# Constant matmuls in TensorE's waits between the last attention tile and the first expert slot

## The chip, the core and the metric

The kernel runs on one core of a Trainium2 chip. Times are microseconds (us) on the device. A core has five engines with a queue each: TensorE (PE in the profile; its weight loads are PEld), VectorE (DVE), ScalarE (ACT), GpSimd (POOL) and SyncE (SP, which here only issues DMAs). They meet through semaphores. TensorE's clock has two levels here, 1.2 and 2.4 GHz; the profile shows the granted share of it (0.50 and 1.00).

## The reference: what is computed

The input x is 8 x 512 x 1024, the context c has the same shape. Two parts follow each other, each added to x through a tanh gate:

```python
x = x + jnp.tanh(g_xattn[0]) * _L0_xattn_ref(c, c, _layernorm(x), ssm_kernel, D, 8)
x = x + jnp.tanh(g_ffn[0]) * _L0_ffn_ref(_layernorm(x), G, gate_w, up_w, down_w, lora_A, lora_B)

# _L0_xattn_ref: per head (8 channels) the outer product of k and v, a causal convolution
# along the sequence, and a contraction with q
kv = einsum('bhil,bhjl->bijhl', k_, v_)
out = causal_conv(kv, ssm_kernel) + kv * D
out = einsum('bijhl,bhil->bjhl', out, q_)

# _L0_ffn_ref: 4096 tokens, 8 experts, the best two of each token
scores = softmax(einsum('bsh,he->bse', x, G))
value, indices = top_k(scores, 2)
gated = silu(gate_w x) * (up_w x)          # per expert, 128 wide
out = down_w gated * w + lora_B (lora_A x) * w
```

## The kernel before

**Attention (function `attend`).** The work is 32 tiles of 128 rows. For each tile TensorE does 8 convolution steps (two heads' halves, h = 0 and 1, times n = 0 to 3) as products of 288 columns with Toeplitz weights t and u, each product in three parts (lines L637 to L639). Step n writes the PSUM tile Y[n % 2]. VectorE multiplies Y with q into z (L519, L522, L525; it then raises z_done) and reduces z into oT (L536; sum_done). One tile behind, and woven into the convolutions of the next tile, come the small steps of the tile: `transpose_o` (8 matmuls, L695), the residual on VectorE (L550), the second layer norm on ScalarE (L436 to L410), `transpose_n2` (8 matmuls, L705), a split into high and low parts (ScalarE L445, VectorE L560), `project` for the router's logits (8 matmuls, L713), a copy on ScalarE (L453), and `turn` (2 transposes, L720). After the last tile nothing is left to weave them into: TensorE's queue then holds them alone, in the order transpose_o, project and turn of tile 30, transpose_n2, project and turn of tile 31.

**Routing (function `route_tokens`).** It starts in a new block, behind a barrier of all engines. VectorE finds each token's two experts in a chain of small operations, ending in `sums` (L920). TensorE counts tokens per expert (12 matmuls into CNT, L1036 to L1047). VectorE works out slots and rows from it (L929 to L952), GpSimd multiplies four blocks `slot_number` (L1018), and after each block TensorE does 16 matmuls of 72 columns into IDX (L1054). From IDX VectorE takes the token list (L966); GpSimd then gathers the rows of the first four slots from device memory (L826). Meanwhile SP loads the weights of experts 0 and 1 and copies pieces of others (L799 to L813).

**Experts (function `experts_on_slots`).** 71 slots of 128 rows follow. Per slot TensorE transposes the rows (`XU`, 8 matmuls, L1228; for slot k + 1 before the products of slot k), makes the first product (`GU`, 24 matmuls of 272 columns, L1241 to L1243), the second one of the slot before (`DD`, 8 matmuls of 512 columns, L1257 to L1260) and two transposes (L1268, L1269). ScalarE and VectorE split XU into high and low parts between (L1134, L1184). All instructions of an engine are issued in the order in which the code names them; no planner moves them.

Of the kernel before, what the change touches and what calls it, by code (L numbers as in the profile page):

```python
# [22 lines left out]
F32R = mybir.dt.float32r  # L23
# [4 lines left out]
P = 128  # L28
# [5 lines left out]
NT = CH // CT  # L34
# [16 lines left out]
HALF = 512  # L51
E, F, R = 8, 128, 16
# [7 lines left out]
GT = 4  # L60
# [3 lines left out]
RW = L + 2 * E  # L64
NB = 4
BACK = SLOTS // NB


def view(ap, dims, shift=0):
# [20 lines left out]
def attend(nc, logits, constants, x_d, c_d, k_d, dskip_d, ag_d, w_d, khi_d, klo_d, kshi_d, kslo_d, out_d, normed_d, whi_d, wlo_d):  # L90
# [3 lines left out]
    with ctx:  # L94
        sb = lambda n, s, dt=F32: ctx.enter_context(nc.sbuf_tensor(n, s, dt))
# [7 lines left out]
        kvhi = [sb(f"kvhi{h}", [P, NC, YC], F32R) for h in range(HT)]  # L103
# [4 lines left out]
        t_hi = [sb(f"t_hi{h}", [P, TW], F32R) for h in range(HT)]  # L108
# [34 lines left out]
        Y = [ctx.enter_context(nc.psum_tensor(f"Y{s}", [P, 2, HALF], F32)) for s in range(2)]  # L143
# [25 lines left out]
        z_done = sem("z_done")  # L169
# [29 lines left out]
        with nc.Block() as block:  # L199
# [433 lines left out]
            def _(eng):  # L633
# [57 lines left out]
                def transpose_o(i, p):  # L691
                    eng.wait_ge(sum_done, 8 * i + 8)
                    eng.wait_ge(common_done, min(2 * i + 3, 2 * NT) if isinstance(i, int) else 2 * i + 3)
                    for c in range(NC):
                        mm = nc.tensor.transpose(OP[:, c * P:(c + 1) * P], oT[p][:, c, :], ident[:])  # L695
                    mm.then_inc(o_ready, 1)

                def transpose_n2(i, p):
                    eng.wait_ge(n2_done, i + 1)
                    if isinstance(i, int) and i < 1:  # L700
                        eng.wait_ge(q_done, i + 2)
                    else:
                        eng.wait_ge(lr_done, i)
                    for c in range(NC):
                        mm = nc.tensor.transpose(XP[:, c * P:(c + 1) * P], n2[p][:, c * P:(c + 1) * P], ident[:])  # L705
                    mm.then_inc(n2t_ready, 1)

                def project(i):
                    eng.wait_ge(n2lo_done, i + 1)
                    eng.wait_ge(q_done, min(i + 3, NT) if isinstance(i, int) else i + 3)  # L710
                    for c in range(NC):

                        mm = nc.tensor.matmul(XP[0:2 * E, 0:2 * P], ag_parts[:, c].rearrange("p o n -> p (o n)"),  # L713
                                              n2_parts[:, c].rearrange("p o n -> p (o n)"), start=c == 0, stop=c == NC - 1)
                    mm.then_inc(ag_ready, 1)

                def turn(i):
                    eng.wait_ge(small_done, i + 1)
                    for half in range(2):
                        mm = nc.tensor.transpose(XP[:, HALF + half * P:HALF + (half + 1) * P],  # L720
                                                 gated[:, half * P:(half + 1) * P], ident[:])
                    mm.then_inc(turned, 1)
# [4 lines left out]
                def body(i, p, first=False, last=False):  # L727
                    shared(i, 0)
                    conv(i, 0, 0)
                    if not first:  # L730
                        transpose_o(i - 1, 1 - p)
                    conv(i, 0, 1)
                    conv(i, 0, 2)
                    if not (isinstance(i, int) and i < 2):
                        project(i - 2)
                    conv(i, 0, 3)
                    shared(i, 1)
                    if not (isinstance(i, int) and i < 2):
                        turn(i - 2)
                    conv(i, 1, 0)  # L740
                    if not first:
                        transpose_n2(i - 1, 1 - p)
                    conv(i, 1, 1)
                    conv(i, 1, 2)
                    if not last:
                        transpose_x(i + 1)
                    conv(i, 1, 3)
# [6 lines left out]
                        body(2 * k + p, p)  # L754
                body(NT - 2, 0)
                body(NT - 1, 1, last=True)
                transpose_o(NT - 1, 1)
                project(NT - 2)
                turn(NT - 2)
                transpose_n2(NT - 1, 1)  # L760
                project(NT - 1)
                turn(NT - 1)


class Chosen:


    def __init__(self, nc, ctx):
        sb = lambda n, s, dt=F32: ctx.enter_context(nc.sbuf_tensor(n, s, dt))
        U32 = mybir.dt.uint32  # L770
        self.token, self.dest = sb("token", [P, SG], U32), sb("dest", [P, SG], U32)
        self.spare_out, self.tables_done = ctx.enter_context(nc.semaphore("spare_out")), ctx.enter_context(nc.semaphore("tables_done"))
        self.need = sb("need", [P, NB, SG], mybir.dt.int32)
        self.opened = sb("opened", [1, NB, E])
        self.scattered = [ctx.enter_context(nc.semaphore(f"scattered{b}")) for b in range(NB)]
        self.own = sb("own", [P, SG, E])
        self.table = sb("table", [P, 2, SG], mybir.dt.int32)
        self.ends = sb("ends", [P, E], mybir.dt.int32)

# [51 lines left out]
def route_tokens(nc, ctx, keep, weights, rows, logits, constants, normed_d, whi_d, wlo_d, bhi_d, blo_d, weight_d, spare_d):  # L831

    sb = lambda n, s, dt=F32: ctx.enter_context(nc.sbuf_tensor(n, s, dt))
    sem = lambda n: ctx.enter_context(nc.semaphore(n))
    ps = lambda n, s: ctx.enter_context(nc.psum_tensor(n, s, F32))
    I32 = mybir.dt.int32
    ident, utri, ones = constants.ident, constants.utri, constants.ones
    utri_r, ones_r = sb("utri_r", [P, P], F32R), sb("ones_r", [P, P], F32R)
    order, iota, grid, number = constants.order, constants.iota, constants.grid, constants.number
    gate, gt = constants.g_ffn, sb("gt2", [P, 1])  # L840
    sc, ta, tb = sb("sc", [P, NT, E]), sb("ta", [P, NT, E]), sb("tb", [P, NT, E])
# [3 lines left out]
    sums = sb("sums", [P, E], F32R)  # L845
# [11 lines left out]
    began, last, shift = sb("began", [P, SG]), sb("last", [P, SG]), sb("shift", [P, NB, SG])  # L857
    need_i = sb("need_i", [P, NB, SG], I32)
    CNT, IDX = ps("CNT", [P, HALF]), ps("IDX", [P, HALF])
    TOT = CNT[:, NT * E:(NT + 1) * E]  # L860

    misc = sem("misc")
# [5 lines left out]
    cnt_done = sem("cnt_done")  # L868
# [131 lines left out]
    def route_scalar(eng):  # L1000
        eng.wait_ge(rt, at["logits"])
        nc.scalar.activation(sc[:], sc[:], ACT.Exp).then_inc(ex_done, 1)
        nc.scalar.copy(utri_r[:], utri[:]).then_inc(misc, 1)
        nc.scalar.copy(ones_r[:], ones[:]).then_inc(misc, 1)
        nc.scalar.activation(gt[:], gate[:], ACT.Tanh).then_inc(misc, 1)

    def route_gpsimd(eng):
# [22 lines left out]

    def route_tensor(eng):

        eng.wait_ge(misc, 3)
        eng.wait_ge(rt, at["chosen"])
        flat = chosen[:].rearrange("p t e -> p (t e)")
        nc.tensor.matmul(CNT[:, 0:NT * E], utri_r[:], flat, start=True, stop=False)  # L1036
        grouped = CNT[:, 0:NT * E].rearrange("p (g t e) -> p g t e", t=GT, e=E)
        by_group = chosen[:].rearrange("p (g t) e -> p g t e", t=GT)
        for s in range(1, GT):

            nc.tensor.matmul(grouped[:, :, s:GT, :], ones_r[:], by_group[:, :, 0:GT - s, :], start=False, stop=False)
        for s in range(1, NT // GT):

            nc.tensor.matmul(grouped[:, s:NT // GT], ones_r[:],
                             groups[:, 0:NT // GT - s, :].rearrange("p g (o e) -> p g o e", o=1)
                             .to_broadcast([P, NT // GT - s, GT, E]), start=False, stop=s == NT // GT - 1)
        nc.tensor.matmul(TOT, ones_r[:], sums[:], start=True, stop=True).then_inc(cnt_done, 1)  # L1047

        for c in range(2):
            for half in range(2):  # L1050
                eng.wait_ge(num_done, 2 * c + half + 1)
                eng.wait_ge(rt, at["row%d%d" % (c, half)])
                for t in range(half * NT // 2, (half + 1) * NT // 2):
                    mm = nc.tensor.matmul(IDX[:, 0:SG], is_row[:, c, t, :], slot_number[:, c, t, :],  # L1054
                                          start=c == 0 and t == 0, stop=c == 1 and t == NT - 1)
        mm.then_inc(idx_done, 1)

    return route_sync, route_gpsimd, route_scalar, route_vector, route_tensor


def experts_on_slots(nc, ctx, keep, constants, weights, rows, whi_d, wlo_d, bhi_d, blo_d, normed_d, rows_d):
# [41 lines left out]
    def slots_gpsimd(eng):  # L1103
        def scatter(k):

            need = [eng.value_load(keep.need[0:1, b, k:k + 1], min_val=1, max_val=16 * (BACK + 2)) for b in range(NB)]  # L1106
            for b in range(NB):
# [21 lines left out]
    def slots_scalar(eng):  # L1129
# [31 lines left out]
        for q in range(1, NB):  # L1161
            slot(q, q)
        with eng.Fori(1, BACK) as j:
            for q in range(NB):
                slot(NB * j + q, q)
        for k in range(NB * BACK, SLOTS):
            slot(k, k % NB, last=k == SLOTS - 1)
        copy_out(SLOTS - 1, (SLOTS - 1) % NB)

    def slots_vector(eng):  # L1170
# [42 lines left out]
        for q in range(1, NB):  # L1213
            slot(q, q)
        with eng.Fori(1, BACK) as j:
            for q in range(NB):
# [5 lines left out]
    def slots_tensor(eng):  # L1222
# [80 lines left out]
        for q in range(1, NB):  # L1303
            slot(q, q)
        with eng.Fori(1, BACK) as j:
            for q in range(NB):
# [97 lines left out]
```

## Time and profile before

| | |
|---|---|
| median of three timed runs | 1500.05 us (1498.8 to 1500.13) |
| profiled execution, its own time | 1499.49 us |
| its span, first to last instruction | 1497.7 us |
| mean granted TensorE clock | 0.97 |
| PE busy | 1398.2 us, 93% |
| DVE busy | 1152.2 us, 77% |
| POOL busy | 1117.3 us, 75% |
| ACT busy | 774.7 us, 52% |
| attention's last convolution ends | 975.98 us after the start |
| first slot's transposes start | 1048.16 us after the start |

The profiled execution takes 1.8 us more than its span; this rest lies before the first and behind the last instruction. Start and end times in the rows are microseconds from the start of the span. Ends of matmuls are modelled by the profiler, their starts are records.

### The profile page before, as it was taken

Reading aid. Unit: us, or ns where it says so; the run is one execution under the profiler, and the core shown is the slowest. Engines: PE = TensorE matmul, PEld = TensorE weight load, DVE = VectorE, ACT = ScalarE, POOL = GpSimd, SP = SyncE. Lnnn points to the kernel's source line nnn. Section 1 sums busy time; section 2 is a strip of 40 time slices with the busy share of each in tenths; the row PEclk is TensorE's granted clock in tenths of the full one; section 3 lists DMA queues with packets and bytes.
Section 4 is the critical chain, followed back from the end, with each engine's and each line's share of the span. In section 5 each row is a group of like instructions: output and inputs, shape, how many; then the busy total and the mean of one; then the engine's idle time right before and its main releaser. Section 6 shows DMA issues by size and latency. Waiting matters only on the chain. (4 is left out here: it accounts for less than half of the span.)

```text
span 1497.7 us, 33735 instructions
## 1 busy us (share of the span) xinstructions
PE 1398.2 (93%) x10290; PEld 1347.3 (90%) x10291; DVE 1152.2 (77%) x1922; ACT 774.7 (52%) x1359; POOL 1117.3 (75%) x985
## 2 busy tenths in 40 slices
PE   3999999999999999999999999933899999999994
PEld 3999999999999999999999999923899999999994
DVE  3999999999999999999999999958354454445452
ACT  5656665666566656665666566410333443343341
POOL 6998999899899989998999899515355555555552
PEclk9999999999999999999999999955999999999997
DMA  6766675777676767676767676436589999999984
GB/s 202 206 217 224 213 229 207 231 207 234 204 228 210 235 201 226 211 228 210 227 210 233 203 226 212 161 130 169 120 199 251 267 232 238 250 271 217 234 179 72
DMA packets 114342, 315.44 MB, mean 211 GB/s; under 512 B 25152, under 2 KB 25664, under 8 KB 114304
## 3 DMA queue, kind: packets, MB, share of 16 engines
q1 hardware_dynamic: 93728, 239.96, 50.9%
q0 software_dynamic: 20576, 75.04, 22.4%
q8 instruction: 16, 0.26, 0.1%
q14 instruction: 22, 0.18, 0.0%
HBM read 215.66 MB, written 100.86 MB: 211 GB/s over the span
## 5 line engine op out<-in xcount | busy, mean ns | idle before, releaser
L536 DVE TENSOR_REDUCE oT<-z 128x128 f32<-128x1280 f32 x256 | 380.5, 1486 | 8.9
L637 PE MATMUL Y<-kvhi,t_hi 128*128 128x288 f32 x1280 | 382.5, 299 | 0.0
L638 PE MATMUL Y<-kvlo,t_hi 128*128 128x288 f32 x1280 | 377.7, 295 | 0.0
L639 PE MATMUL Y<-kvhi,t_lo 128*128 128x288 f32 x1280 | 377.1, 295 | 0.0
L309 POOL TENSOR_TENSOR kvlo<-kv,kvhi 128x1152 fp32r<-128x1152 f32 x128 | 340.7, 2686 | 0.0
L292 POOL TENSOR_TENSOR kv<-cT 128x768 f32<-128x768 f32 x128 | 239.1, 1868 | 9.1 <-DMA cT<-in_c 9.1
L637 PEld LDWEIGHTS Y<-kvhi,t_hi 128*128 128x128 f32 x1280 | 240.5, 188 | 0.6
L638 PEld LDWEIGHTS Y<-kvlo,t_hi 128*128 128x128 f32 x1280 | 240.8, 188 | 0.0
L639 PEld LDWEIGHTS Y<-kvhi,t_lo 128*128 128x128 f32 x1280 | 240.8, 188 | 0.0
L519 DVE TENSOR_TENSOR z<-Y,qT 128x512 f32<-128x512 f32 x256 | 176.8, 691 | 28.2 <-PE Y L639 16.2
L1241 PE MATMUL GU<-wt_hi,xu_hi 128*128 x568 | 170.5, 300 | 0.0
L1243 PE MATMUL GU<-wt_lo,xu_hi 128*128 x568 | 164.4, 290 | 0.0
L1242 PE MATMUL GU<-wt_hi,xu_lo 128*128 x568 | 163.5, 288 | 0.0
L637 PE MATMUL Y<-kvhi,u_hi 128*128 128x288 f32 x512 | 155.0, 303 | 0.0
L1109 POOL TENSOR_TENSOR clear<-own 1x1 f32<-1x1 f32 x284 | 44.2, 183 | 144.2 <-issue 115.1
L639 PE MATMUL Y<-kvhi,u_lo 128*128 128x288 f32 x512 | 151.3, 295 | 0.0
L638 PE MATMUL Y<-kvlo,u_hi 128*128 128x288 f32 x512 | 151.1, 295 | 0.0
L303 POOL TENSOR_TENSOR diff<-kv 128x576 f32<-128x576 f32 x64 | 92.1, 1439 | 65.8 <-ACT kv L353 62.9
L364 ACT CAST kvhi<-kv 128x1152 fp32r<-128x1152 f32 x128 | 140.8, 1149 | 0.4 <-POOL kv L295 0.4
L522 DVE TENSOR_TENSOR z<-Y,qT 128x384 f32<-128x384 f32 x256 | 140.4, 549 | 0.0
L1112 POOL DMA_INDIRECT out<-made,dest x71 | 113.0, 1591 | 27.0 <-issue 19.7
L515 DVE TENSOR_TENSOR Y<-Y,common 128x576 f32<-128x576 f32 x128 | 97.9, 765 | 36.1 <-PE Y L639 36.1
(174 smaller groups left out, 3266.4 us busy)
## 6 DMA issues: line engine op xcount, KB each, us to landing
cT<-in_c SPq DMA_DIRECT2D x32, 768.0 KB, 8.0
t_hi<-khi SPq DMA_DIRECT2D x64, 384.0 KB, 3.6
t_lo<-klo SPq DMA_DIRECT2D x64, 384.0 KB, 5.0
u_hi<-kshi SPq DMA_DIRECT2D x64, 320.0 KB, 5.8
u_lo<-kslo SPq DMA_DIRECT2D x64, 320.0 KB, 6.8
x_nat<-in_x SPq DMA_DIRECT2D x32, 512.0 KB, 4.1
out<-x_new SPq DMA_DIRECT2D x32, 512.0 KB, 4.8
normed<-n SPq DMA_DIRECT2D x32, 512.0 KB, 7.4
```

The lines of the kernel that those rows point to most:

```text
L292: nc.gpsimd.tensor_tensor(view(o, [[YC, NC // 2], [IB, ND - 1], [1, IB]], IB), view(cc, [[WR, NC // 2], [0, ND - 1], [1, IB]]), view(cc, [ ...
L309: nc.gpsimd.tensor_tensor(kvlo[h][:, c0:c0 + NC // 2, :], kv[:, c0:c0 + NC // 2, :], kvhi[h][:, c0:c0 + NC // 2, :].bitcast(F32), ALU.subt ...
L364: nc.scalar.copy(kvhi[h][:, c0:c0 + NC // 2, :], kv[:, c0:c0 + NC // 2, :]).then_inc(kvhi_done, 1)
L519: nc.vector.tensor_tensor(view(zz, [[ZC, 2], [2 * SK, ND], [2, IB]]), view(y, [[HALF, 2], [IB, ND], [1, IB]]), view(q, [[WR, 2], [0, ND], ...
L522: nc.vector.tensor_tensor(view(zz, [[ZC, 2], [2 * IB, ND - 1], [2, IB]], 1), view(y, [[HALF, 2], [IB, ND - 1], [1, IB]], IB), view(q, [[WR ...
L536: nc.vector.tensor_reduce(oT[p][:, 2 * r:2 * r + 2, h * IB:(h + 1) * IB], view(z[s][:], [[ZC, 2], [2, IB], [2 * IB, ZS], [1, 2]]), AX.XY, ...
L637: nc.tensor.matmul(out, w_hi[:, w], m_hi[:, c, :], start=start, stop=False)
L638: nc.tensor.matmul(out, w_hi[:, w], m_lo[:, c, :], start=False, stop=False)
L639: return nc.tensor.matmul(out, w_lo[:, w], m_hi[:, c, :], start=False, stop=stop)
L1241: nc.tensor.matmul(out, xt_hi[p][:, c, :], wh, start=c == 0, stop=False)
L1242: nc.tensor.matmul(out, xt_lo[p][:, c, :], wh, start=False, stop=False)
L1243: mm = nc.tensor.matmul(out, xt_hi[p][:, c, :], wl, start=False, stop=c == NC - 1)
```

## The change

Before some of TensorE's waits between the last convolution and the first slot, a number of matmuls is inserted whose result nobody reads. Each has 128 x 128 weights and 256 moving columns in the type fp32r. In attention they write to half a bank of Y[0], with the Toeplitz weights and the kv tile that lie there anyway; TensorE waits first for z_done at 8 * NT - 1, since VectorE has to have read Y[0]. In the routing they write to a new PSUM tile `UNUSED`, with the constants `ones` and `utri`. For that the two constants move into one tile `sums_r`, which lives as long as the slots do.

```diff
+def keep_busy(nc, out, weights, moving, count):
+    for _ in range(count):
+        nc.tensor.matmul(out, weights, moving, start=True, stop=True)
...
                 body(NT - 1, 1, last=True)
+                eng.wait_ge(z_done, 8 * NT - 1)
+
+                def idle(count):
+                    keep_busy(nc, Y[0][:, 0, 0:2 * P], t_hi[0][:, 0:P], kvhi[0][:, 0, 0:2 * P], count)
+
+                idle(40)
                 transpose_o(NT - 1, 1)
                 project(NT - 2)
                 turn(NT - 2)
+                idle(30)
                 transpose_n2(NT - 1, 1)
+                idle(20)
                 project(NT - 1)
+                idle(3)
                 turn(NT - 1)
...
+        self.sums = sb("sums_r", [P, 2 * P], F32R)
...
-    utri_r, ones_r = sb("utri_r", [P, P], F32R), sb("ones_r", [P, P], F32R)
+    utri_r, ones_r = keep.sums[:, 0:P], keep.sums[:, P:2 * P]
...
+    UNUSED = ps("UNUSED", [P, HALF])
...
     def route_tensor(eng):
+        def idle(count):
+            keep_busy(nc, UNUSED[:, 0:2 * P], ones_r, keep.sums[:], count)
+
         eng.wait_ge(misc, 3)
+        idle(60)
         eng.wait_ge(rt, at["chosen"])
...
         for c in range(2):
             for half in range(2):
+                idle(((105, 16), (36, 16))[c][half])
                 eng.wait_ge(num_done, 2 * c + half + 1)
                 eng.wait_ge(rt, at["row%d%d" % (c, half)])
...
         mm.then_inc(idx_done, 1)
+        idle(60)
```

The order of TensorE's instructions shows where they stand. The first place is the end of attention, before the change (Y is the convolution, OP and XP take the small steps):

```order
L639 MATMUL Y<-kvhi,t_lo 128x288
L695 MATMUL OP<-const_ident,oT 128x128 x8
L713 MATMUL XP<-n_parts,ag_parts 16x256 x8
L720 MATMUL XP<-const_ident,gated 128x128 x2
L705 MATMUL XP<-const_ident,n 128x128 x8
L713 MATMUL XP<-n_parts,ag_parts 16x256 x8
L720 MATMUL XP<-const_ident,gated 128x128 x2
```

And the same place in the changed kernel, where L72 is the line of `keep_busy`:

```order
L645 MATMUL Y<-kvhi,t_lo 128x288
L72 MATMUL Y<-kvhi,t_hi 128x256 x40
L701 MATMUL OP<-const_ident,oT 128x128 x8
L719 MATMUL XP<-n_parts,ag_parts 16x256 x8
L726 MATMUL XP<-const_ident,gated 128x128 x2
L72 MATMUL Y<-kvhi,t_hi 128x256 x30
L711 MATMUL XP<-const_ident,n 128x128 x8
L72 MATMUL Y<-kvhi,t_hi 128x256 x20
L719 MATMUL XP<-n_parts,ag_parts 16x256 x8
L72 MATMUL Y<-kvhi,t_hi 128x256 x3
L726 MATMUL XP<-const_ident,gated 128x128 x2
```

Nothing has changed places; 93 matmuls stand between the old ones, ahead of the instruction that waits each time. The second place is TensorE's queue from the last count of the routing to the first slot, before (CNT and IDX are the routing's PSUM tiles, XU is the slots'):

```order
L1047 MATMUL CNT<-sums,ones_r 128x8
L1054 MATMUL IDX<-slot_number,is_row 128x72 x64
L1277 TENSOR_LOAD table
L1278 REGISTER_ALU
L1279 TENSOR_LOAD table
L1228 MATMUL XU<-const_ident,slot_rows 128x128 x16
```

and after:

```order
L1068 MATMUL CNT<-sums,sums_r 128x8
L72 MATMUL UNUSED<-sums_r 128x256 x105
L1076 MATMUL IDX<-slot_number,is_row 128x72 x16
L72 MATMUL UNUSED<-sums_r 128x256 x16
L1076 MATMUL IDX<-slot_number,is_row 128x72 x16
L72 MATMUL UNUSED<-sums_r 128x256 x36
L1076 MATMUL IDX<-slot_number,is_row 128x72 x16
L72 MATMUL UNUSED<-sums_r 128x256 x16
L1076 MATMUL IDX<-slot_number,is_row 128x72 x16
L72 MATMUL UNUSED<-sums_r 128x256 x60
L1300 TENSOR_LOAD table
L1251 MATMUL XU<-const_ident,slot_rows 128x128 x16
```

Here the four blocks of 16 are now parted by constant matmuls, and 60 stand between the last block and the reading of the slot table. Another 60 stand ahead of the first CNT matmul. In all 386 are added: 93 in attention, 293 in the routing.

## Rows read from the trace of the kernel before

**Rows 1.** Windows: stretch, us, busy time by engine, granted clock, DMA share, GB/s.

```profile
978.00:981.00 3.00, 0.00 (x0) 0.00 (x0) 2.96 (x5) 0.00 (x0) 0.00 (x0) 0.93 0.00 0
981.00:984.00 3.00, 2.66 (x13) 2.34 (x14) 0.94 (x2) 0.00 (x0) 0.00 (x0) 0.50 0.00 0
...
1026.00:1032.00 6.00, 3.45 (x16) 3.31 (x16) 6.00 (x3) 0.00 (x0) 3.73 (x1) 0.50 0.39 75
```

**Rows 2.** Timeline of PE, end of attention: start, us, operation, count, [idle before].

```profile
975.03 0.29 PE L637 MATMUL Y<-kvhi,t_hi 128*128 128x288 f32 x1
...
975.69 0.29 PE L639 MATMUL Y<-kvhi,t_lo 128*128 128x288 f32 x1
...
981.34 1.97 PE L695 MATMUL OP<-const_ident,oT 128*128 128x128 f32 x8 [5.36 <-DVE oT L536]
...
982.96 2.06 PE L713 MATMUL XP<-n_parts,ag_parts 128*16 128x256 f32 x8
...
985.46 0.69 PE L720 MATMUL XP<-const_ident,gated 128*128 128x128 f32 x2 [0.45 <-ACT gated L453]
...
989.05 1.97 PE L705 MATMUL XP<-const_ident,n 128*128 128x128 f32 x8 [2.90 <-ACT n L410]
...
993.38 1.89 PE L713 MATMUL XP<-n_parts,ag_parts 128*16 128x256 f32 x8 [2.36 <-DVE n_parts L560]
```

**Rows 3.** Timeline of PE, the same steps inside the attention loop.

```profile
900.11 1.10 PE L713 MATMUL XP<-n_parts,ag_parts 128*16 128x256 f32 x8
903.84 0.38 PE L720 MATMUL XP<-const_ident,gated 128*128 128x128 f32 x2
...
921.78 1.09 PE L695 MATMUL OP<-const_ident,oT 128*128 128x128 f32 x8
```

**Rows 4.** Timeline of VectorE and ScalarE between those steps.

```profile
976.70 0.28 DVE L525 TENSOR_TENSOR z<-Y,qT 128x128 f32<-128x128 f32 x1
...
983.35 1.28 DVE L550 SCALAR_TENSOR_TENSOR x_new<-OP,gt,x_nat 128x1024 f32<-128x1024 f32 x1 [2.06 <-PE OP L695]
...
985.05 0.36 ACT L453 COPY gated<-XP 16x256 f32<-16x256 f32 x1 [16.38 <-PE XP L713]
985.32 0.20 ACT L430 ACTIVATE low<-sum 128x1 f32<-128x1 f32 x1
...
998.93 0.20 ACT L1005 ACTIVATE gt<-const_g_ffn 128x1 f32<-128x1 f32 x1
```

**Rows 5.** Timeline of PE, routing and first slots.

```profile
1006.57 0.55 PE L1036 MATMUL CNT<-chosen,utri_r 128*128 128x256 f32 x1 [10.16 <-DVE sums L920]
...
1008.91 0.35 PE L1047 MATMUL CNT<-sums,ones_r 128*128 128x8 f32 x1
1021.71 3.63 PE L1054 MATMUL IDX<-slot_number,is_row 128*128 128x72 f32 x16 [12.44 <-POOL slot_number L1018]
...
1032.42 3.63 PE L1054 MATMUL IDX<-slot_number,is_row 128*128 128x72 f32 x16 [2.96 <-POOL slot_number L1018]
1036.54 3.63 PE L1054 MATMUL IDX<-slot_number,is_row 128*128 128x72 f32 x16 [0.49 <-POOL slot_number L1018]
1048.16 1.94 PE L1228 MATMUL XU<-const_ident,slot_rows 128*128 128x128 f32 x8 [8.00 <-issue]
1052.56 1.94 PE L1228 MATMUL XU<-const_ident,slot_rows 128*128 128x128 f32 x8 [2.45 <-DVE xu_lo L1184]
1054.15 0.57 PE L1241 MATMUL GU<-wt_hi,xu_hi 128*128 x1
...
1055.65 0.31 PE L1241 MATMUL GU<-wt_hi,xu_hi 128*128 x1
...
1057.81 0.29 PE L1243 MATMUL GU<-wt_lo,xu_hi 128*128 x1
```

**Rows 6.** Timeline of POOL: the first gather.

```profile
1041.37 1.02 POOL L826 DMA_INDIRECT slot_rows<-normed,token  x1 [4.88 <-DVE token L966]
```

**Rows 7.** DMA issues from 980 to 1080: count, median us from issue to landing.

```profile
slot_rows<-normed,token POOLq DMA_INDIRECT x8, 5.6
```

More of the change, by code:

```diff
@@ L1002, in route_scalar @@
         nc.scalar.activation(sc[:], sc[:], ACT.Exp).then_inc(ex_done, 1)
-        nc.scalar.copy(utri_r[:], utri[:]).then_inc(misc, 1)
-        nc.scalar.copy(ones_r[:], ones[:]).then_inc(misc, 1)
+        nc.scalar.copy(utri_r, utri[:]).then_inc(misc, 1)
+        nc.scalar.copy(ones_r, ones[:]).then_inc(misc, 1)
         nc.scalar.activation(gt[:], gate[:], ACT.Tanh).then_inc(misc, 1)
@@ L1031, in route_tensor @@
     def route_tensor(eng):
+        def idle(count):
+            keep_busy(nc, UNUSED[:, 0:2 * P], ones_r, keep.sums[:], count)
         eng.wait_ge(misc, 3)
+        idle(60)
         eng.wait_ge(rt, at["chosen"])
         flat = chosen[:].rearrange("p t e -> p (t e)")
-        nc.tensor.matmul(CNT[:, 0:NT * E], utri_r[:], flat, start=True, stop=False)
+        nc.tensor.matmul(CNT[:, 0:NT * E], utri_r, flat, start=True, stop=False)
         grouped = CNT[:, 0:NT * E].rearrange("p (g t e) -> p g t e", t=GT, e=E)
@@ L1039, in route_tensor @@
         for s in range(1, GT):
-            nc.tensor.matmul(grouped[:, :, s:GT, :], ones_r[:], by_group[:, :, 0:GT - s, :], start=False, stop=False)
+            nc.tensor.matmul(grouped[:, :, s:GT, :], ones_r, by_group[:, :, 0:GT - s, :], start=False, stop=False)
         for s in range(1, NT // GT):
-            nc.tensor.matmul(grouped[:, s:NT // GT], ones_r[:],
+            nc.tensor.matmul(grouped[:, s:NT // GT], ones_r,
                              groups[:, 0:NT // GT - s, :].rearrange("p g (o e) -> p g o e", o=1)
                              .to_broadcast([P, NT // GT - s, GT, E]), start=False, stop=s == NT // GT - 1)
-        nc.tensor.matmul(TOT, ones_r[:], sums[:], start=True, stop=True).then_inc(cnt_done, 1)
+        nc.tensor.matmul(TOT, ones_r, sums[:], start=True, stop=True).then_inc(cnt_done, 1)
         for c in range(2):
             for half in range(2):
+                idle(((105, 16), (36, 16))[c][half])
                 eng.wait_ge(num_done, 2 * c + half + 1)
```

## The prediction

> **What bounds the kernel now.** I read the chain that ended last first: up to 975.98 us and again from the first slot on it is TensorE, with hardly a gap. Between them it passes from engine to engine, and TensorE is late only by the duration of its own small pieces. So I read the timeline of that stretch, TensorE's and then VectorE's and ScalarE's [rows 2, 4, 5], beside the windows with the granted clock [rows 1]. The reader is to see this: the last convolution starts at 975.69 and takes 0.29 [rows 2], so TensorE is idle from 975.98. The clock is full until about 980.6: the window from 978 to 981 has a mean of 0.93, which is 0.42 us of its 3 us at half, and from 981 it is 0.50 [rows 1]. That is 4.6 us after the last matmul. It stays at 0.50, through 7.75 us of nearly unbroken IDX matmuls from 1021.71 on [rows 1, 5], until the first slot's GU matmuls: these start 0.23 apart at 1054.15 and, from 1055.65 on, 0.127 apart [rows 5]. So every matmul of the stretch runs at 1.2 GHz. The same steps inside the loop, at 2.4 GHz, take about half: 1.09 against 1.97 for the 8 transposes, 1.10 against 2.06 and 1.89 for the projection, 0.38 against 0.69 for the two turns [rows 2, 3].
>
> **What the change can give: matmuls on the path at the full clock.** Provided the added matmuls keep the clock up, I go along the path.
>
> At the end of attention. The spacing of an added matmul (256 columns) is in no row. At full clock 288 columns are (975.69 - 975.03) / 5 = 0.132 apart [rows 2], 272 columns (1057.81 - 1055.65) / 17 = 0.127 [rows 5]; eight transposes of 128 columns are (1.09 - 0.27) / 7 = 0.117 or less apart [rows 3]. Bounds 0.111 and 0.132; I take 0.120, next to the 272.
> - The first 40 start when z_done has its value, at 976.70 + 0.28 = 976.98 [rows 4], and end at 977.03 + 40 x 0.12 = 981.83. The transposes could start at 981.34 [rows 2]: 0.5 late. They take 1.07 instead of 1.97 and end at 982.90 against 983.31: 0.4 won.
> - Behind them the projection of tile 30 is not on the path by its data, but ScalarE takes its result (985.05) ahead of the layer norm (985.32) in its queue [rows 4]. The projection now starts at 982.7 and ends at 983.8, ScalarE's copy ends at 984.19. The residual ends at 982.94 + 1.28 = 984.22. The layer norm starts at 984.26 instead of 985.32: 1.06 won. That is more than the transposes alone give.
> - n2 is then ready at 989.05 - 1.06 = 987.99. The 30 start at 984.24 + 0.22 (turn) and end at 988.06: 0.07 late, nothing. The transposes end at 989.11 against 991.02: 1.9 won. The 20 last until 991.3, and their successor is due at 993.38 - 1.9 = 991.5: free. Projection 1.10 for 1.89: 2.7 won. The 3 lie under ScalarE's copy (0.36). Turn 0.38 for 0.69: 3.0 won at the barrier.
>
> In the routing. TensorE waits for ScalarE's constants, 998.93 + 0.20 = 999.13 [rows 4], now 996.1. Its 60 end at 996.1 + 7.2 = 1003.3; chosen is due at 1006.57 - 3.0 = 1003.6. The 12 CNT matmuls take 2.69 (1006.57 to 1008.91 + 0.35) [rows 5] and I halve them to 1.4: 1.3 won. The 105 take 12.6; before, 1021.71 - 1009.26 = 12.45, and they start about 0.15 ahead of the count's end: even. IDX block: 16 in 3.63, 0.215 apart; no row has it at full clock. The transposes' 0.216 became 0.11 there, with the same weights of 128 x 128, so 16 take about 1.9. Bounds: no gain at all (3.6) and half. Of four blocks only the last is on the path, since GpSimd's products are what ends the waits before them [rows 5]: 1.7 won. Blocks of the last pair are 4.12 apart (1032.42, 1036.54); 16 x 0.11 + 16 x 0.12 = 3.7 fits. The 16 and 36 between the first and third block: 10.7 us, 32 x 0.11 + 52 x 0.12 = 9.8, fits. The last 60 take 7.2 in a gap of 8.0 [rows 5] in which VectorE and GpSimd build the tables.
>
> First slots. XU of slot 0: 1.94 becomes 1.04, 0.9 won. XU of slot 1 to the first GU: 1054.15 - 1052.56 = 1.59 becomes 0.8, 0.8 won. The first GU steps: 1.50 up to 1055.65 for 6 spacings, at 0.127 this is 0.76: 0.7 won. Behind them the clock was full before too, and nothing changes until the end.
>
> Sum: 3.0 + 1.3 + 1.7 + 0.9 + 0.8 + 0.7 = 8.4 us. The profiled execution took 1499.49 (span 1497.7 and 1.8 around it), 0.56 below the median of the runs: 1491.1 to 1491.7; I say 1491.3.
>
> With the spacing at 0.132 the 40, 30, 20, 60 and 105 come late by another 0.5, 0.3, 0.2, 0.4 and 1.3: 2.7 less, a sum of 5.7. At 0.111 the 40 come 0.35 earlier: 8.8. An IDX at no gain takes 1.7 more. The moved constants cost nothing: ScalarE writes the same two tiles, at another address. That VectorE reads PSUM while TensorE writes another bank is what the loop does throughout.
>
> **The rivals.**
>
> *The clock falls again before the first slot.* IDX would end at 1040.17 - 6.0 = 1034.2, the last 60 at 1041.2, XU of slot 0 start at 1042.2, XU of slot 1 at 1045.7, GU at 1046.5. If transposes do not hold the clock up, there are 5.3 us with nothing that does, more than the 4.6 us after which it fell before [rows 1, 2]. For it: the IDX matmuls, as long as they lasted, did not raise the clock, so not every matmul counts alike. Against it: the clock rose 1.5 us after the first GU, sooner than a stretch that began only there would suggest. Price: XU of slot 1 at half 0.8, and the GU steps 0.7 to (24 x 0.1) 2.4: 8.4 falls to 6.9 or 5.2, 1492.6 to 1494.3.
>
> The Trainium skill (TensorE: Matmul & The Clock Gate, Part 4: PE-mode transpose) says that transposes do not count as busy time for the clock gate as other matmuls do, which would make this case the rule. The trace of before cannot decide it: it has no stretch of transposes alone at the full clock.
>
> *The gathered rows come late.* SP's copies of weight pieces start only 3 us earlier, with the barrier, the gathers 6.0 us earlier, so they share the DMA engines for longer. The first is issued at 1041.37 [rows 6] and a gather lands 5.6 us later [rows 7]: 1047.0, before 1048.16. Moved by 6.0 that is 1041.0, and 1042.2 is when it is wanted. If the landing follows the copies and moves by 3.0 alone, it is at 1044.0, 1.8 late: 1492.9.
>
> *The clock falls at the barrier.* TensorE is idle there from 993.4 to 996.1, 2.7 us, less than 4.6. If it falls, the 60 start at 0.215. With 3 us of that they end 1.3 late (1492.4); all 60 at half end at 1009.0, 5.4 late, and the count gains nothing: 8.4 - 6.7 = 1.7, 1497.8, which is no change.
>
> *Slower: the added matmuls do not hold the clock.* Then they cost more than the waits have room for, since they stand ahead of what waits. At 0.215 the 40 (30 of them before 980.6) end 1.4 late, the 30 another 3.3, the 20 1.9, the 60 5.4. From the count on TensorE is the bound: 105, 16, 36, 16 at 0.215 and four blocks of 3.63 are 51.7 us against 30.9, 20.8 late, and the last 60 add 4.9. Together 38: 1537. It decides from a spacing of 0.12 + 8.4 / 255 = 0.153 on (255 are the 40, 30, 20, 60 and 105, which fill their waits). For it: IDX matmuls did not raise the clock, and half of the added ones multiply constants of zeros and ones. Against it: the 288-column products, as dense as these, keep a spacing of 0.132 to the end of attention [rows 2], and dense GU raised it within 1.5 us; what differs in IDX is that it streams only 72 columns in each 0.215 us.
>
> **How the numbers follow.** As worked out, 1491.3 (1490.3 to 1493.5 with the spacing's bounds and a poor IDX): 0.50. The clock lost before the first slot, or rows late, 1492.2 to 1494.3: 0.28. The clock lost at the barrier, 1492.4 to 1497.8: 0.13. A cost not seen here that eats the gain or a part of it, about 1499: 0.04. Slower, up to 1537: 0.05. A measurement here tells 0.2%, 3 us, from no change. Faster than 1497.0 holds for the first two and for most of the third: 0.86; within 3 us of before 0.08; slower 0.06. The range 1489.8 to 1496.5 leaves out the rest of the third case and the last ones.
>
> **What would show it.** The windows have 1.00 from 975 to the slots. The added matmuls are 0.12 apart. OP's eight transposes take about 1.07 and start near 981.8. The layer norm's first operation starts at 984.3. The barrier is passed 3.0 earlier, CNT takes 1.4, the last IDX block 1.9, XU of slot 0 starts 6.0 earlier (near 1042.2) and GU of slot 0 7.7 earlier. From there on all 71 slots are as before, shifted by 8.4. The prediction is wrong if the clock shows 0.50 anywhere in the stretch, if an added block ends after what it was to wait for by more than 0.5, or if VectorE's and GpSimd's pieces of the routing get longer.

## The result, and the profile after

| | before | after |
|---|---|---|
| median | 1500.24 us (20 runs) | 1496.97 us (20 runs) |
| all runs | 1498.51 to 1503.8 | 1494.09 to 1505.48 |
| ratio, 95% interval | | 0.9978 [0.9969, 0.9987] |
| span of the profiled execution | 1497.7 us | 1492.3 us |
| its mean granted clock | 0.97 | 0.994 |

The kernel is faster by 0.2%, 3.3 us. The forecast was 1491.3, with a range to 1496.5: the sign is right, the size is less than half, and the median lies outside the range. A second series gave 0.9970 [0.9958, 0.9981].

The first thing to see is that the profiled execution of after, at 1494.09, is the fastest of its 20. So there are two gaps to explain: from 8.4 us to the 5.4 of this profile, and from there to the 3.3 of the median.

The windows of the profile after (stretch, us, busy time by engine, granted clock, DMA share, GB/s):

```profile
978.00:981.00 3.00, 3.00 (x27) 3.00 (x26) 2.97 (x5) 0.00 (x0) 0.00 (x0) 1.00 0.02 5
981.00:984.00 3.00, 3.00 (x28) 2.76 (x26) 1.28 (x2) 0.00 (x0) 0.00 (x0) 1.00 0.00 0
...
1044.00:1048.00 4.00, 1.55 (x11) 1.34 (x10) 1.23 (x1) 1.01 (x1) 0.00 (x0) 0.83 0.96 276
1048.00:1052.00 4.00, 4.00 (x27) 4.00 (x26) 1.31 (x3) 1.01 (x1) 0.00 (x0) 0.74 0.03 5
```

The clock no longer falls at 980.6 as in [rows 1]; it is full up to the first slot, and there it is at half for 3.4 us in all (a mean of 0.83 over 4 us is 1.36 us at half, one of 0.74 over 4 us is 2.08). TensorE's timeline in the same profile, against [rows 2, 5]:

```profile
977.33 5.06 PE L72 MATMUL Y<-kvhi,t_hi 128*128 128x256 f32 x40 [1.05 <-DVE z L531]
982.23 1.04 PE L701 MATMUL OP<-const_ident,oT 128*128 128x128 f32 x8
...
988.53 1.03 PE L711 MATMUL XP<-const_ident,n 128*128 128x128 f32 x8
...
993.47 0.44 PE L726 MATMUL XP<-const_ident,gated 128*128 128x128 f32 x2
996.68 7.45 PE L72 MATMUL UNUSED<-sums_r 128*128 128x256 f32 x60 [2.77 <-ACT gt L1022]
1004.01 0.39 PE L1057 MATMUL CNT<-chosen,sums_r 128*128 128x256 f32 x1
...
1005.27 0.25 PE L1068 MATMUL CNT<-sums,sums_r 128*128 128x8 f32 x1
1005.38 12.84 PE L72 MATMUL UNUSED<-sums_r 128*128 128x256 f32 x105
...
1032.83 1.98 PE L1076 MATMUL IDX<-slot_number,is_row 128*128 128x72 f32 x16 [0.16 <-POOL slot_number L1035]
1034.64 7.42 PE L72 MATMUL UNUSED<-sums_r 128*128 128x256 f32 x60
1043.62 1.06 PE L1251 MATMUL XU<-const_ident,slot_rows 128*128 128x128 f32 x8 [1.56 <-issue]
1047.14 1.94 PE L1251 MATMUL XU<-const_ident,slot_rows 128*128 128x128 f32 x8 [2.45 <-DVE xu_lo L1207]
```

The last convolution matmul starts at 975.98 here and at 975.69 before, so 0.29 us have to be added to what is won from there on. Then: at the end of the last `turn` 2.5 + 0.29 = 2.8 us are won, at the end of IDX (1034.81 against 1040.17) 5.65, at the transposes of slot 0 only 4.83, at those of slot 1 5.7. Between IDX and slot 0 0.8 us is lost, and the reason stands in VectorE's timeline of the same profile:

```profile
1034.99 0.75 DVE L980 TENSOR_TENSOR own<-expert,const_iota 128x576 f32<-128x576 f32 x1
1035.66 0.23 DVE L983 TENSOR_SCALAR token<-IDX 128x72 uint32<-128x72 f32 x1
```

IDX is ready at 1034.81, but VectorE is still at work on `own`, and takes the token list 0.85 us later. Before, it had waited 0.75 us for IDX here:

```profile
1040.20 0.23 DVE L966 TENSOR_SCALAR token<-IDX 128x72 uint32<-128x72 f32 x1 [0.75 <-PE IDX L1054]
```

The IDX block became 1.65 us shorter, and half of that was not to be had.

The second profile of the same kernel, of an execution of 1498.59 us (span 1496.8), shows what a long execution loses: it is the slowest of its series of eight, as the first is the fastest of its twenty, and the medians of both series (1496.97 and 1496.39) lie between the two. TensorE's timeline:

```profile
993.77 0.52 PE L72 MATMUL Y<-kvhi,t_hi 128*128 128x256 f32 x3
994.39 0.44 PE L726 MATMUL XP<-const_ident,gated 128*128 128x128 f32 x2
997.60 10.09 PE L72 MATMUL UNUSED<-sums_r 128*128 128x256 f32 x60 [2.77 <-ACT gt L1022]
1007.52 0.28 PE L1057 MATMUL CNT<-chosen,sums_r 128*128 128x256 f32 x1
```

and its windows:

```profile
996.00:999.00 3.00, 1.40 (x6) 1.41 (x7) 1.97 (x6) 1.53 (x5) 3.00 (x5) 0.63 0.76 262
999.00:1002.00 3.00, 3.00 (x16) 3.00 (x15) 2.79 (x7) 0.00 (x0) 0.85 (x2) 0.50 0.94 291
...
1050.00:1053.00 3.00, 2.47 (x15) 2.50 (x16) 0.55 (x2) 1.01 (x1) 0.00 (x0) 0.73 0.03 5
1053.00:1056.00 3.00, 3.00 (x19) 2.92 (x17) 1.14 (x3) 0.00 (x0) 0.94 (x1) 0.70 0.00 0
...
1059.00:1062.00 3.00, 3.00 (x17) 3.00 (x16) 0.75 (x3) 1.39 (x2) 0.00 (x0) 0.57 0.00 0
```

The clock fell in the 2.77 us of idleness at the barrier. The 60 behind it took 10.09 us in place of 7.45, and the count waited 2.6 us for matmuls that nobody reads. It fell again at slot 0, 0.8 us after the idle 2.45 us there had ended, and a third time in the 2.20 us of idleness between the first product of slot 0 and the work on slot 1 (below: at slot 1). All three idle stretches are shorter than the 4.6 us after which it fell in the profile before. When the transposes of slot 3 start, the second profile is 5.1 us behind the first (1066.09 against 1061.01): 0.9 of it was there before the first added matmul, 2.5 came up to the end of IDX, 0.4 up to the transposes of slot 2 and 1.3 behind them.

The granted clocks of the 28 runs of the changed kernel say the same without a profile. A mean clock c over the span s means 2 x (1 - c) x s of half clock: 17.9 us at 0.994, 29.9 at 0.990. The three runs at 0.994 took 1493.8 to 1494.1, the seven at 0.991 have a median of 1496.9, the seven at 0.990 one of 1498.6. A line through all 28 has 0.42 us of time per us of half clock (correlation 0.87), and 0.34 without the one of 1505.48. This is a coarse measure: the mean comes in steps of 0.001, which are 3 us of half clock, and some 14.5 of the 17.9 us lie outside this stretch, for the most part at the end of the kernel (0.50 from 1480 us on). The mean is 0.995 even where the stretch has no half clock at all (all idle stretches filled, below).

### The profile page after: what moved, and what is told of

Same layout as the page of the kernel before. It is cut to its first block and busy times, and to the rows that moved or that the text cites. A ratio compares the mean times of both kernels' runs of the same rounds, so it can differ in the third digit from the quotient of the medians.

```text
span 1492.3 us, 34506 instructions
## 1 busy us (share of the span) xinstructions
PE 1432.7 (96%) x10676; PEld 1383.5 (93%) x10677; DVE 1152.5 (77%) x1922; ACT 775.3 (52%) x1359; POOL 1117.9 (75%) x985
```

## The experiments

Theory A: the mechanism is as predicted, and the rest is lost where TensorE idles 2.2 to 2.8 us and the clock falls in some executions, at one place or another. The rivals: B, the matmuls added to attention are themselves late; C, all of the loss lies at the first slots; D, two fillings remove the same loss.

**Attention's part alone.** No added matmul in the routing:

```diff
         eng.wait_ge(misc, 3)
-        idle(60)
...
-                idle(((105, 16), (36, 16))[c][half])
...
         mm.then_inc(idx_done, 1)
-        idle(60)
```

> Only the 93 added matmuls of attention are kept, none in the routing. Theory A (the changed kernel loses in many executions because the clock falls while TensorE idles 2.8 us at the barrier, and the 60 matmuls behind it then run at half): here nothing is queued behind the barrier, so the 2.5 us won up to the barrier stay in every execution: 1497.7, ratio 0.9983, and the executions are no further apart than those of the kernel before. Rival B (the added matmuls of attention themselves end late in many executions): nearer to before, 1499 or more, and spread over several us.

Measured 0.9983 [0.9974, 0.9991], 1498.29 beside 1501.09 of before in the same series (12 runs). The ratio is the one that A gave. The executions spread over 4.1 us, but so do those of before (5.5), so the spread decides nothing. B would have needed a ratio near 1 and falls. The profile, of the slowest of the 12, shows the clock full until after the barrier and at half from then to the first slot:

```profile
994.00:998.00 4.00, 0.23 (x2) 0.00 (x0) 2.37 (x7) 2.19 (x5) 3.25 (x4) 1.00 0.45 154
998.00:1002.00 4.00, 0.00 (x0) 0.00 (x0) 3.69 (x10) 0.00 (x0) 1.26 (x3) 0.53 0.96 319
```

Counted from the last convolution matmul, the transposes of slot 0 start 2.8 us sooner than before. At the first slots this execution loses all of it: GU runs at half for 4.3 us, where before it did for 1.5, and the clock falls once more at slot 1.

**The routing's part alone.** The four `idle` calls and the wait in attention are out:

```diff
-                eng.wait_ge(z_done, 8 * NT - 1)
-                idle(40)
...
-                idle(30)
-                idle(20)
-                idle(3)
```

> Only the 293 added matmuls of the routing are kept, so the clock is at half when the first 60 start. Theory A: the 60 run at 0.215 apart at least at first and end 1.3 to 5.4 us after the count could start; behind them the clock is full and CNT, IDX and the first transposes give back about 3.0 (1.2, 0.9, 0.9). Net between 1.7 won and 2.4 lost: 1498.5 to 1502.6. Rival B (the routing's part is sound and attention's is not): 3 won at least, 1497 or less.

Measured 0.9999 [0.9990, 1.0007], 1500.86 beside 1501.09 (12 runs). 233 of these 293 matmuls run at the full clock, the IDX blocks and slot 0 too, and the kernel is no faster. One cost shows in the profile, the 60 that start at half:

```profile
999.34 8.95 PE L72 MATMUL UNUSED<-sums_r 128*128 128x256 f32 x60 [2.77 <-ACT gt L1016]
1008.13 0.28 PE L1051 MATMUL CNT<-chosen,sums_r 128*128 128x256 f32 x1
```

They end 8.79 us after their start. This profile is of the fastest of the 12. Its 60 start 0.21 us later than TensorE was free in the profile before (999.13), so the count was due at 1006.78 and is 1.35 us late; what comes behind wins back that and, here, 2.2 us more.

At the end of attention this kernel does what the one before did, and its clock does something else:

```profile
970.00:980.00 10.00, 6.15 (x47) 5.91 (x45) 9.16 (x15) 0.00 (x0) 0.00 (x0) 0.94 0.00 0
980.00:985.00 5.00, 3.49 (x16) 2.74 (x16) 2.74 (x3) 0.00 (x0) 0.00 (x0) 0.50 0.01 3
985.00:990.00 5.00, 1.43 (x7) 1.01 (x7) 0.36 (x2) 3.53 (x7) 0.00 (x0) 0.84 0.26 105
```

The last convolution matmul ends at 976.15 and the clock falls at 978.9 by windows of 0.25 us, 2.7 us later; before, it took 4.6. So the 4.6 was one draw. And the clock rises again near 985.7, with nothing on TensorE since the fall but eight transposes, a projection and the first turn, and falls again near 989.1. Before, the same steps left it at half.

**The barrier filled.** ScalarE rounds the two constants inside attention, where it idles, so that TensorE needs to wait for nothing behind the barrier:

```diff
+                eng.wait_ge(later_in, 16 * len(constants.later))
+                nc.scalar.copy(constants.sums[:, 0:P], constants.utri[:])
+                nc.scalar.copy(constants.sums[:, P:2 * P], constants.ones[:])
                 take_small(NT - 2)
...
                 turn(NT - 1)
+                idle(3)
...
-        eng.wait_ge(misc, 3)
-        idle(60)
+        idle(78)
```

> The changed kernel, but ScalarE rounds the two constants inside attention, in its idle time before the last small steps, so that TensorE's added matmuls start right behind the barrier (78 in place of 60), with 3 more ahead of the barrier. The idle stretch of 2.8 us becomes about 0.5. Theory A: the clock no longer falls there in any execution, median near the best executions of the changed kernel, 1494.3 (ratio 0.9961), spread under 2 us. Rival C (the loss of the median lies at the first slots, where the profiled execution too shows half clock): as the changed kernel, 1497, with its spread of 5 us.

Measured 0.9969 [0.9957, 0.9980], 1496.12 beside 1501.09 (6 runs, 1494.09 to 1497.39). This is midway between the two forecasts (0.9961, and 0.9978 as the changed kernel), and the interval holds both, so the time proves nothing; the spread, 3.3 us, is less than C has and more than A. The profile does: the idle stretch is 0.30 us, the clock is full through it, and CNT starts when `sums` is ready. But the loss at the first slots is larger than in the first profile of the changed kernel, and a second one shows at slot 1:

```profile
998.00:1002.00 4.00, 4.00 (x36) 4.00 (x35) 3.69 (x10) 0.00 (x0) 0.23 (x1) 1.00 0.99 362
1044.00:1046.00 2.00, 0.00 (x0) 0.00 (x0) 0.96 (x1) 1.00 (x1) 0.00 (x0) 0.74 1.11 342
1046.00:1048.00 2.00, 1.59 (x9) 1.62 (x9) 0.26 (x1) 0.00 (x0) 0.00 (x0) 0.50 0.33 56
...
1056.00:1060.00 4.00, 4.00 (x25) 4.00 (x24) 1.88 (x5) 1.26 (x2) 0.00 (x0) 0.67 0.00 0
```

That ScalarE's two copies have left its queue behind the barrier gives nothing by itself: CNT starts 28.15 us after the start of the last convolution matmul, against 28.03 in the first profile of the changed kernel. One open end: of the three executions with a mean clock of 0.994 one took 1497.16, as long as those at 0.991.

**The first slots filled.** 18 constant matmuls between the transposes of slots 0 and 1:

```diff
-        idle(60)
+        idle(66)
...
         transposes(0, 0)
+        keep_busy(nc, D[1][:, 0:2 * P], keep.sums[:, P:2 * P], keep.sums[:], 18)
```

> The changed kernel with 18 more of the constant matmuls between the transposes of slot 0 and those of slot 1, into a PSUM tile not yet used, and 66 instead of 60 behind the last IDX block. Theory A: only the 1.5 us of half clock that the profiled execution shows there (transposes of slot 1 0.8, first GU steps 0.7) go: median 1495.5, spread as before. Rival C (the first slots are where most executions lose): median 1493 and a spread under 2 us. If a transpose held the clock up by itself, no difference to the changed kernel.

Measured 0.9963 [0.9949, 0.9976], 1494.92 beside 1501.09 (6 runs, 1492.24 to 1498.05). The spread stayed at 5.8 us, as A has it. Forecast as ratios were 0.9968 (A) and 0.9952 (C); the interval holds both, the value is nearer to A. GU runs at the full clock from its first step. At the barrier and at slot 1 the clock still falls:

```profile
998.00:1002.00 4.00, 4.00 (x24) 4.00 (x23) 3.71 (x9) 0.00 (x0) 0.84 (x2) 0.59 0.95 302
1002.00:1004.00 2.00, 2.00 (x19) 2.00 (x18) 1.84 (x5) 0.00 (x0) 0.00 (x0) 1.00 1.03 392
1056.00:1060.00 4.00, 4.00 (x22) 4.00 (x21) 1.41 (x4) 0.99 (x1) 0.89 (x1) 0.59 0.09 34
```

The 60 take 8.93 us in this one. They start at 996.59, and the clock goes down only at 997.9, 1.3 us after the idle stretch has ended and with some ten of them done at the full clock; in the profile of the transposes (below) it is 1.5 us. So the fall can come behind the idle stretch, in the middle of dense work. C does not hold: with the first slots' stretch filled, the falls elsewhere remain and so does the spread. A's 1.5 us was read from one mild execution: in the second profile of the changed kernel 15 steps of GU run at half, not 6.

**All idle stretches filled.** Both changes above (with 66 behind IDX), and 18 more where TensorE waits for ScalarE after the first product of slot 0:

```diff
             first_product(k, p, odd)
+            if first:
+                keep_busy(nc, D[1][:, 0:2 * P], constants.sums[:, P:2 * P], constants.sums[:], 18)
```

> All idle stretches from the last convolution to the second slot are filled: the added matmuls start right behind the barrier (78), 66 stand behind the last IDX block, 18 between the transposes of slots 0 and 1, and 18 between the first product of slot 0 and its two transposes, where TensorE idles 2.5 us for ScalarE's table load and two profiles showed the clock falling. Theory A (what the changed kernel lacks is clock lost in idle stretches of 2.2 to 2.8 us, in some executions at one, in some at another): gains add up, granted clock 1.00 in every window from 975 us to 1080 us, 1.3 us less than with the slots' filling alone and 2 less than with the barrier's alone: ratio 0.9950 (1493.6 where before is at 1501.1). Rival D (the two fillings remove the same loss): ratio 0.9963, as with the slots' filling alone.

Measured 0.9947 [0.9933, 0.9960], 1492.68 beside 1501.29 (5 runs, 1492.25 to 1493.43). One window over the whole stretch of the profile has the full clock:

```profile
975.00:1080.00 105.00, 101.36 (x802) 97.16 (x801) 66.95 (x123) 21.36 (x39) 36.97 (x39) 1.00 0.55 152
```

The gains add up and the spread shrinks from 5 us and more to 1.2. The ratio alone excludes D by little (the interval ends at 0.9960, D stood at 0.9963, and that value came from the slots' filling, whose own interval begins at 0.9949). The profiles exclude it: with the slots' filling alone the clock falls at the barrier and at slot 1, here nowhere. A is shown: with no idle stretch above 1.05 us there is no fall in this profile or in that of the other filled kernel, the mean clock is 0.995 or 0.996 in all ten executions of the two, and the time that the changed kernel lacked is there.

**The token list first.** The changed kernel, with VectorE's four operations behind the token list instead of ahead of it:

```diff
-        link(V.tensor_copy(keep.table[:, 0, :], expert[:]))
-        link(V.tensor_scalar(keep.table[:, 1, :], keep.table[:, 0, :], 1, None, ALU.bitwise_and))
-        V.tensor_copy(keep.ends[:], end)
...
         eng.wait_ge(idx_done, 1)
...
+        link(V.tensor_copy(keep.table[:, 0, :], expert[:]))
+        link(V.tensor_scalar(keep.table[:, 1, :], keep.table[:, 0, :], 1, None, ALU.bitwise_and))
+        V.tensor_copy(keep.ends[:], end)
...
```

> The changed kernel with VectorE's four operations moved behind the token list, and nothing else. Token list within 0.1 us of the end of the last IDX matmul in place of 0.85 us, and the transposes of slot 0 start 0.8 us sooner behind IDX: 8.0 us after its end in place of 8.8. If the rows land late instead, TensorE waits for the DMA and the 8.8 stay.

```profile
1034.47 0.23 DVE L978 TENSOR_SCALAR token<-IDX 128x72 uint32<-128x72 f32 x1 [0.51 <-PE IDX L1076]
```

That is 0.11 us behind the end of IDX (1032.38 + 1.98 = 1034.36), and the transposes of slot 0 start at 1042.43, 8.07 behind it. So the 0.8 us was VectorE's queue, not the DMAs. This is one execution, of 1492.79 us.

**Both together.**

> As the kernel with all stretches filled, and VectorE takes the token list from IDX ahead of four operations (two of the expert table, ends, own) that stood before it in its queue. If VectorE's queue and not the IDX matmuls ends last there, as the profile of the changed kernel shows (IDX done at 1034.81, token list at 1035.66), the token list comes 0.8 earlier and the time is 0.8 less: ratio 0.9945. If the gathers of the rows then wait for the copies of weight pieces on the DMA engines, slot 0 starts no earlier and there is no difference.

Measured 0.9938 [0.9924, 0.9951], 1491.43 beside 1501.29 (5 runs, 1491.14 to 1491.56). This is the fastest version: 9.9 us below before, its runs all under the fastest of the other filled kernel, by 1.25 us at the median where 0.8 was expected. From the end of IDX to slot 0 its profile has 8.06 us against 8.79: 0.73 is accounted for, the other 0.5 is not. (The two profiled executions differ by 1.70 us, and 0.55 of that was there before the first added matmul; for the others this is not known.)

**Transposes in the long wait.**

```diff
-                idle(((105, 16), (36, 16))[c][half])
+                if c == 0 and half == 0:
+                    for _ in range(112):
+                        nc.tensor.transpose(UNUSED[:, 0:P], ident[:], ident[:])
```

> The changed kernel, but the 105 constant matmuls before the first IDX block are replaced by 112 transposes of 128 x 128 (the identity by itself, into UNUSED), about 12.5 us of nothing but transposes. If transposes do not hold the clock up, it falls within about 5 us of their start, they go from 0.11 apart to 0.22, and the first IDX block comes about 9 us late: over 1500. If they hold it up as other matmuls do, 1.00 throughout and no difference to the changed kernel, 1494 to 1500.

```profile
1006.49 12.45 PE L1074 MATMUL UNUSED<-const_ident 128*128 128x128 f32 x112
```

The clock is 1.00 in the window from 1006 to 1018 and the transposes are 0.11 apart to the end: they hold the clock up as well as the products do. This is one execution, of 1496.43 us.

**The changed kernel again.**

> The changed kernel once more, for another profile of it. Theory A: its first 60 matmuls of the routing take 7.45 us as in the first profile, or up to 10 us where the clock fell at the barrier, and the time is longer by as much as they are; the transposes of slot 1 or the first GU steps run at half in this one too. Rival B: the 60 take 7.45 and the time is still at the median of 1497.

Its profile is the second one above: 10.09 us for the 60, as A has it. Eight runs, 1493.78 to 1498.59.

**The stretch in every profile.** From the start of the last convolution matmul to the start of slot 3's transposes, where every profile is at the full clock again. What lies outside, by this table 1406.3 to 1408.3 us, differs by up to 2.0 us from execution to execution and has no added matmul in it.

| profile | stretch, us | span, us | where the clock falls |
|---|---|---|---|
| before | 90.83 | 1497.7 | end of attention, half to slot 0 |
| changed kernel, first profile | 85.03 | 1492.3 | slot 0 |
| changed kernel, second profile | 89.16 | 1496.8 | barrier, slot 0, slot 1 |
| attention's part alone | 90.81 | 1499.1 | barrier, half to slot 0; slot 1 |
| routing's part alone | 89.12 | 1495.5 | end of attention (twice), slot 0 |
| barrier filled | 87.81 | 1494.1 | slot 0, slot 1 |
| first slots filled | 86.50 | 1493.7 | barrier, slot 1 |
| all idle stretches filled | 83.78 | 1491.3 | nowhere |
| token list first | 84.31 | 1491.0 | slot 0 |
| all filled, token list first | 83.03 | 1489.6 | nowhere |
| transposes in the long wait | 88.07 | 1494.6 | barrier, slot 0, slot 1 |

Of the eight profiles that have attention's and the routing's added matmuls (or transposes in place of 105 of them), the two without a fall take 83.0 and 83.8 us, the two with one 84.3 and 85.0, the two with two 86.5 and 87.8, the two with three 88.1 and 89.2. Against before, 7.8 us are won with every hole closed and VectorE's queue mended, near the 8.4 of the forecast, though the forecast had not closed those holes; the changed kernel won 5.8 in one execution and 1.7 in the other.

## Why the prediction was wrong, step by step

- **The clock is held by the added matmuls: right.** In the first profile it is 1.00 in every window while they run (the 60 at the barrier alone run partly at half in other profiles, behind the idle stretch there), 0.1225 apart in attention (4.90 / 40) and 0.121 to 0.122 in the routing. The slower rival, 1537, did not come; constants do as well as data.
- **The end of attention, 3.0: nearly right.** 2.8 came. The 40 took 4.90 instead of 4.80, the rest is as worked out, ScalarE's queue included: the layer norm's first operation starts at 984.63 against 985.32 [rows 4], 0.98 won with the 0.29, where 1.06 was forecast.
- **CNT 1.3, IDX 1.7.** CNT takes 1.51 instead of 1.4. The IDX block halves (1.98 for 3.63), but 0.8 of the 1.7 is clipped by VectorE, which was late next. The step asked only what TensorE does with IDX, not what its reader is doing at the earlier time; the wait of 0.75 us was in the trace before, though in no row that I chose.
- **First slots, 0.9 + 0.8 + 0.7.** The 0.9 came. Of the 0.8 and 0.7 nothing came in the first profile of the changed kernel (with the clock held, in the kernel with the first slots filled, the 0.8 is there, and GU's six spacings take 0.84, where I had 0.76); in the second the transposes of slot 1 kept the clock for the most part (1.16 us), but GU ran 15 steps at half, more than before. I gave "the clock falls again before the first slot" 0.28 as a rival; the clock fell there in both profiles of the changed kernel. Its reason was half wrong: transposes do hold the clock, so it is the idle 1.56 and 2.45 us around those of slot 0 that let it fall, and the 2.45 is enough: with the first at 0.80 (token list first) it fell too. The Trainium skill (TensorE: Matmul & The Clock Gate, Part 4: PE-mode transpose) has transposes not count as busy in the same way as other matmuls, and the full clock not come on for them. This trace does not agree where they are to hold the clock: 12.45 us of them ran at 1.00. Whether they alone can raise it is shown by no run; with a projection and a turn behind them it rose once, at 985.7, in the profile of the routing's part alone.
- **The failed step: "TensorE is idle there from 993.4 to 996.1, 2.7 us, less than 4.6".** I took the one fall of the profile before, 4.6 us behind the last matmul, for the time that an idle stretch must last. The same wait at the end of attention has it at 2.7 us in the profile of the routing's part alone. In the second profile of the changed kernel the clock falls in the 2.77 us at the barrier, and the 60 matmuls behind it turn the fall into 2.6 us of delay. I gave this rival 0.13 and priced it from 1492.4 on; of the five profiles with the full clock ahead of the barrier and the 60 behind it, three have the fall (the 60 take 10.09, 8.93 and 8.94 us) and two not (7.45 and 7.44). The two are the executions of 1494.09 and 1492.79, and both were below every median of such a kernel. That the falls at the barrier and at the slots together are what the median lacks is shown by the kernel with all of them filled (0.9947, no half clock in the stretch); how the loss divides among the places over many executions is not.
- **A place not seen.** TensorE also idles 2.2 us behind the first product of slot 0 (2.20 and 2.21 in the profiles; VectorE's `h` ends the wait, behind a table load of 1.28 us on ScalarE). I wrote that nothing changes there; in four profiles the clock falls in it or within 0.3 us of its end and the transposes behind run at half (1.87 to 1.91 for 1.04), in a fifth it falls 1.3 us behind its end. The late rows, the other rival, did not come in the changed kernel; only the profile of the routing's part alone names their landing as what ended TensorE's wait.
- **The range.** All of my cases were alternatives, one execution's cost each. They were shares of one and the same median, and could come together. The case that came, the clock lost at the barrier, was priced up to 1497.8, and the range stopped at 1496.5.

## What to carry to other kernels

Filling TensorE's waits pays in full only when every wait on the way is filled: a hole of 2.2 to 2.8 us lets the clock fall in some executions, in it or up to 1.5 us behind it, and then the filler itself, queued ahead of real work, makes the work late. Price a hole by what stands behind it, not by its own length, and look at the spread of the runs, since one profile shows one draw. When an engine's step gets shorter, look at what its reader was doing at that time before counting the gain.

## What the runs showed of the hardware

- The clock fell at idle stretches of 2.77 us (barrier), 2.45 us (slot 0) and 2.20 us (behind slot 0's product) in some executions and not in others; at the barrier and behind slot 0's product both are seen in the same kernel.
- The fall came in the idle stretch (1.9 us after its start at the barrier, second profile) or behind its end: 1.3 and 1.5 us into the 60 matmuls of the barrier, 0.8 and 0.9 us behind the 2.45 us at slot 0.
- After the same wait at the end of attention it fell 4.6 us behind the last matmul in one profile and 2.7 us in another.
- Behind a fall it rose after different times of dense GU products: 1.5 us in the profile before, 4.3 in that with attention's part alone (17 spacings of 0.22 to 0.23, then 0.16 and 0.12).
- 112 transposes in a row kept the full clock; 72-column matmuls with 128 x 128 weights ran at 0.11 to 0.12 apart at it, and never raised it from half in the profile before.
- A matmul of 256 columns in fp32r is spaced by 0.121 to 0.1225 at full clock.
